# Whole fp32 products as the stationary operand of a CIN layer, with the next tile turned inside a group

**Profile.** One profiled execution on the slowest core, in us unless ns is written; L12 is line 12 of the kernel. 1 busy time (PEld: TensorE's weight loads), 2 busy tenths in 40 slices (PEclk: granted clock), 3 DMA queues, 4 the chain that ended last, 5 costly groups with the idle time before them and its releaser, 6 DMA issues.

```text
span 327.5 us, 3528 instructions
## 1 busy us (share of the span) xinstructions
PE 244.4 (75%) x1234; PEld 191.8 (59%) x1234; DVE 182.1 (56%) x233; ACT 153.3 (47%) x230; POOL 180.3 (55%) x160
## 2 busy tenths in 40 slices
PE   0899002269794086979993988999588979999997
PEld 0397002146372074748883865788477748888796
DVE  0768000279959036595773587594736795686200
ACT  1300031135657234563757465664845763656512
POOL 5777777778888777787888778888100000000000
PEclk9999655758967569677996999599969987999999
DMA  6911010376730016774200367630006663000000
GB/s 190 393 22 9 6 8 6 78 229 218 235 88 7 6 18 208 224 221 122 63 6 7 92 212 232 223 91 8 2 11 217 221 224 128 22 0 0 2 0 2
DMA packets 22082, 33.17 MB, mean 101 GB/s; under 512 B 5626, under 2 KB 8250, under 8 KB 21938
## 3 DMA queue, kind: packets, MB, share of 16 engines
q1 hardware_dynamic: 17074, 31.67, 28.7%
q0 software_dynamic: 4992, 1.29, 4.6%
HBM read 6.10 MB, written 0.00 MB: 19 GB/s over the span
## 4 chain that ended last, share of the span: by engine, by line
PE 41%; POOL 26%; issue 13%; ACT 9%; DVE 6%; DMA 4%; SPq 1%; ACTq 0%
POOL emb L289 26%; PE bank L628 9%; PE bank L618 6%; PE bank L592 5%; PE bank L593 5%; PE bank L596 5%; PE bank L580 3%; ACT z_sb L348 3%; ACT ext L309 2%; DVE right L458 2%; PE bank L602 2%; PE bank L645 2%; PE bank L610 2%; DMA left<-turned 1%; ACT prod_hi L333 1%
## 5 line engine op out<-in xcount | busy, mean ns | idle before, releaser
L289 POOL DMA_INDIRECT emb<-in_tbl,ids x156 | 180.1, 1154 | 50.0 <-issue 47.2
L333 ACT CAST prod_hi<-right 117x1024 fp32r<-117x1024 f32 x48 | 50.5, 1052 | 50.0 <-DVE right L458 40.8
L471 DVE TENSOR_TENSOR prod_lo<-right,prod_hi 117x1024 fp32r<-117x1024 f32 x48 | 58.4, 1216 | 6.7 <-ACT prod_hi L333 6.7
L592 PE MATMUL bank<-prod_hi,wr 117*128 117x512 f32 (+1 forms) x112 | 55.2, 493 | 7.2 <-ACT prod_hi L331 7.2
L458 DVE TENSOR_TENSOR right<-right,bank 117x1024 f32<-117x1024 f32 x48 | 57.8, 1210 | 2.7 <-DMA right<-turned 2.7
L618 PE MATMUL bank<-diag,x_sb 128*128 128x320 f32 x128 | 43.9, 460 | 13.4 <-ACT z_sb L348 13.3
L593 PE MATMUL bank<-prod_hi,wr 117*128 117x512 f32 (+1 forms) x112 | 48.8, 436 | 0.0
L580 PE MATMUL bank<-ident,ext 128*123 128x128 f32 x64 | 14.8, 426 | 44.8 <-ACT ext L311 44.8
L596 PE MATMUL bank<-prod_lo,wr 117*128 117x512 f32 (+1 forms) x112 | 41.6, 444 | 2.9 <-DVE prod_lo L468 1.5
L348 ACT COPY z_sb<-bank 128x320 f32<-128x320 f32 x64 | 41.2, 753 | 1.6 <-PE bank L618 1.6
L580 PEld LDWEIGHTS bank<-ident,ext 128*123 128x123 f32 x64 | 13.9, 326 | 46.2 <-issue 46.2
(11 more groups left out here) (61 smaller groups left out, 200.2 us busy)
## 6 DMA issues: line engine op xcount, KB each, us to landing
right<-turned SPq DMA_DIRECT2D x96, 234.0 KB
left<-turned SPq DMA_DIRECT2D x48, 78.0 KB
emb<-in_tbl,ids POOLq DMA_INDIRECT x156, 2.4
w<-in_w SPq DMA_DIRECT2D x1, 2496.0 KB, 9.0
wt<-in_wt SPq DMA_DIRECT2D x2, 512.0 KB, 10.3
right<-in_w SPq DMA_DIRECT2D x1, 448.0 KB, 3.4
right<-in_w_mirror SPq DMA_DIRECT2D x1, 448.0 KB, 4.2
ids<-in_ids SPq DMA_DIRECT2D x1, 78.0 KB, 2.2
```

Source lines behind the costliest of these rows:

```text
L289: nc.gpsimd.indirect_dma_start(out=emb[:, t % NE, f * D:(f + 1) * D], out_offset=None, in_=A[f"tbl_{f}"], in_offset=bass.IndirectOffsetOnA ...
L333: nc.scalar.copy(prod_hi[c % NH][0:R], right[right_index(c) % NR][0:R]).then_inc(s_hi, 1)
L471: nc.vector.tensor_tensor(prod_lo[c % NH][0:R], right[right_index(c) % NR][0:R], prod_hi[c % NH][0:R].bitcast(F32), ALU.subtract).then_inc ...
L592: nc.tensor.matmul(x, wr[0:r, k, 1, :], hi[0:r, n, :], start=(k == 0), stop=False)
```

**Old kernel.**

| | before |
|---|---|
| device time, median of 3 | 328.23 us (326.04 to 329.48) |
| profiled execution, own time | 329.7 us |
| its span in the profile | 327.5 us |
| mean granted TensorE clock | 0.844 of full speed |
| PE / weight loads (PEld) busy | 244.4 us (75%) / 191.8 us (59%) |
| VectorE / ScalarE busy | 182.1 us (56%) / 153.3 us (47%) |
| POOL busy | 180.3 us (55%) |
| chain that ended last, by engine | PE 41%, POOL 26%, issue 13%, ACT 9%, DVE 6%, DMA 4% |

**Computes.**

```python
e  = stack([tbl_f[ids[:, f]] for f in range(39)], axis=1)        # (512, 39, 16)
# layer 1: M0 = 39, mi = 39;  layer 2: mi = 128
z  = einsum('bmd,bnd->bdmn', X0, Xi).reshape(B, 16, 39 * mi)
Xi = einsum('bdp,po->bod', z, W)                                  # W0: (1521, 128), W1: (4992, 128)
z  = sum(concat([X1, X2], axis=1), axis=-1)                       # (512, 256)
h  = concat([z, dense_ctx], axis=1)
h  = maximum(h @ W_top1 + b_top1, 0); h = maximum(h @ W_top2 + b_top2, 0)
y  = h @ W_top3                                                   # (512, 1)
```

**Patch.** The products stay whole in fp32 and become the stationary operand of layer 1: for each of the 7 products, 4 matmuls of 128 product columns against the 128 columns of `wr`, which is now the sum of its two parts in fp32. The result comes out with samples on partitions, so the copy `take_x1t` and the second turn are gone, as are `split_hi` and `split_lo` and their buffers; `right` has 9 buffers instead of 6 and is released by layer 1. The next tile is turned after the third chunk (i == 2) of a tile's last group instead of ahead of the group, with the order of `interact`, `turn_e`, the `z` copies, the spreads and the multiplies changed to fit.

```diff
-NR = 6
-NH = 3
+NR = 9
...
     for q in range(GS):
-        out = out + (tile[q // GROUPS + 1] if turns_first(q) else []) + (group[q - 1] if q else [])
-    return out + group[GS - 1]
+        out = out + (z[q - 1][0:2] if q else []) + (tile[q // GROUPS + 1] if turns_first(q) else [])
+        out = out + (z[q - 1][2:4] if q else []) + e[q]
+    return out + z[GS - 1]
...
-        wr = sb("wr", [R, KT, 2, O], F32R)
+        wr = sb("wr", [R, KT, O])
...
                 if rc >= NR:
-                    sp.wait_ge(s_lo, right_chunk(rc - NR) + 1)
+                    sp.wait_ge(s_l1, right_chunk(rc - NR) + 1)
...
@@ ScalarE
-            def split_hi(c):
-                act.wait_ge(s_prod, c + 1)
...
-                    nc.scalar.copy(prod_hi[c % NH][0:R], right[right_index(c) % NR][0:R]).then_inc(s_hi, 1)
-            def take_x1t(q):
+            def take_x1(q):
                 act.wait_ge(s_l1, (q + 1) * CHUNKS)
-                nc.scalar.copy(x1t_sb[q % 2][:, :], x_bank(q)[:, :]).then_inc(s_x1t, 1)
-            def take_x1(q):
-                act.wait_ge(s_xt, q + 1)
...
                         if i == 0:
-                            take_x1t(q - 1)
-                        if i == 1:
                             take_x1(q - 1)
...
-                    if i == 0 and turns_first(q):
+                    if i == 2 and turns_first(q):
                         extend(q // GROUPS + 1)
                         take_turned_a(q // GROUPS + 1)
+                    if i == (2 if turns_first(q) else 1) and q < GS - 1:
+                        take_left(q + 1)
+                    if q > 0 and 1 <= i < 3:
+                        take_z(q - 1, 2 * i - 2)
+                        take_z(q - 1, 2 * i - 1)
@@ VectorE
-            def split_lo(c):
-                dve.wait_ge(s_hi, c + 1)
...
-                    nc.vector.tensor_tensor(prod_lo[c % NH][0:R], right[right_index(c) % NR][0:R],
-                                            prod_hi[c % NH][0:R].bitcast(F32), ALU.subtract).then_inc(s_lo, 1)
...
-                    late = turns_first(q) and i > 0
-                    if not late:
-                        multiply(c + 3)
-                    split_lo(c + 2)
-                    if i == 0 and turns_first(q):
+                    if q > 0 and i == 0:
+                        for j in range(SUB):
+                            spread(q - 1, j)
+                    if i == 1 and turns_first(q):
                         take_turned_d(q // GROUPS + 1)
...
-                    if late:
-                        multiply(c + 3)
+                    multiply(c + 3)
@@ TensorE
-                hi, lo = prod_hi[c % NH], prod_lo[c % NH]
-                pe.wait_ge(s_hi, c + 1)
+                pe.wait_ge(s_prod, c + 1)
                 for n, k in enumerate(tiles_of(i)):
-                    nc.tensor.matmul(x, wr[0:r, k, 1, :], hi[0:r, n, :], start=(k == 0), stop=False)
-                    nc.tensor.matmul(x, wr[0:r, k, 0, :], hi[0:r, n, :], start=False, stop=False)
-                pe.wait_ge(s_lo, c + 1)
-                for n, k in enumerate(tiles_of(i)):
-                    last = nc.tensor.matmul(x, wr[0:r, k, 0, :], lo[0:r, n, :], start=False, stop=(k == KT - 1))
+                    prod = right[right_index(c) % NR][0:r, n, :] if i else prod0[q % 2][:, :]
+                    for j in range(SUB):
+                        last = nc.tensor.matmul(x[:, j * O:(j + 1) * O], prod[:, j * P:(j + 1) * P], wr[0:r, k, :],
+                                                start=(k == 0 and j == 0), stop=(k == KT - 1 and j == SUB - 1))
                 last.then_inc(s_l1, 1)
...
             for q in range(GS):
-                if turns_first(q):
-                    turn_tile(q // GROUPS + 1)
                 for i in range(CHUNKS):
                     c = q * CHUNKS + i
-                    if q > 0 and i == 0:
-                        turn_e(q - 1)
                     layer1(c)
-                    if q > 0:
-                        if i == 1:
-                            turn_x1(q - 1)
-                        if i >= 2:
-                            interact(q - 1, 2 * i - 4)
-                            interact(q - 1, 2 * i - 3)
+                    if i == 2 and turns_first(q):
+                        turn_tile(q // GROUPS + 1)
+                    if q > 0 and 1 <= i < 3:
+                        interact(q - 1, 2 * i - 2)
+                        interact(q - 1, 2 * i - 1)
+                    if i == 3:
+                        turn_e(q)
```

More of the change, by code:

```diff
@@ L90, in turn_entries @@
     tile = [[("tile", t, b) for b in range(4)] for t in range(TILES)]
-    group = [[("e", q, 0)] + [("z", q, j) for j in range(SUB)] for q in range(GS)]
+    e = [[("e", q, 0)] for q in range(GS)]
+    z = [[("z", q, j) for j in range(SUB)] for q in range(GS)]
     out = tile[0]
     for q in range(GS):
-        out = out + (tile[q // GROUPS + 1] if turns_first(q) else []) + (group[q - 1] if q else [])
-    return out + group[GS - 1]
+        out = out + (z[q - 1][0:2] if q else []) + (tile[q // GROUPS + 1] if turns_first(q) else [])
+        out = out + (z[q - 1][2:4] if q else []) + e[q]
+    return out + z[GS - 1]
 def field(m):
@@ L137, in cin_tower @@
         right = [right_all[:, 2 * p:2 * p + 2, :] for p in range(NR)]
[L138 to L142, removed]
         x1_sb = [sb(f"x1_sb{p}", [P, SUB, O]) for p in range(2)]
@@ L155, in cin_tower @@
         spare = right_all[:, :, :].rearrange("p a b -> p (a b)")
-        spare_hi = prod_hi_all[:, :, :].rearrange("p a b -> p (a b)")
-        spare_lo = prod_lo_all[:, :, :].rearrange("p a b -> p (a b)")
         w0 = spare[:, 0:KT * O]
         w0_mirror = spare[:, KT * O:2 * KT * O]
-        w0_parts = spare_hi[:, 0:2 * KT * O].rearrange("p (k h o) -> p k h o", h=2, o=O)
-        place = [spare_lo[:, p * STEP * R:(p + 1) * STEP * R] for p in range(3)]
+        w0_parts = sb("w0_parts", [P, KT, 2, O], F32R)
+        place_all = sb("place", [P, 3, STEP * R], F32R)
+        place = [place_all[:, p, :] for p in range(3)]
         bank = [ctx.enter_context(nc.psum_tensor(f"bank{n}", [P, 512], F32)) for n in range(8)]
@@ L209, in cin_tower @@
         s_prod = sem("s_prod")
-        s_hi = sem("s_hi")
-        s_lo = sem("s_lo")
         s_l1 = sem("s_l1")
-        s_x1t = sem("s_x1t")
-        s_xt = sem("s_xt")
         s_x1 = sem("s_x1")
@@ L322, in take_left @@
                 nc.scalar.copy(ps_left[q % 2][0:R, :], left[q % NL][0:R, :]).then_inc(s_left_ps, 1)
-            def split_hi(c):
-                if c >= CH:
-                    return
-                act.wait_ge(s_prod, c + 1)
[L328 to L332, removed]
-                    nc.scalar.copy(prod_hi[c % NH][0:R], right[right_index(c) % NR][0:R]).then_inc(s_hi, 1)
-            def take_x1t(q):
+            def take_x1(q):
                 act.wait_ge(s_l1, (q + 1) * CHUNKS)
-                nc.scalar.copy(x1t_sb[q % 2][:, :], x_bank(q)[:, :]).then_inc(s_x1t, 1)
-            def take_x1(q):
-                act.wait_ge(s_xt, q + 1)
                 nc.scalar.copy(x1_sb[q % 2][:, :, :],
@@ L379, in _ @@
             act.wait_ge(s_placed, 2 * KT)
-            for k in range(0, KT, 2):
-                r = ROWS0 if k == 0 else R
-                nc.scalar.copy(wr[0:r, k, :, :], ps_place[k][0:r, 0:2 * O].rearrange("p (h o) -> p h o", h=2)).then_inc(s_wr_a, 1)
+            for k in range(KT):
+                r = R if k else ROWS0
+                nc.scalar.copy(wr[0:r, k, :], ps_place[k][0:r, 0:O]).then_inc(s_wr_a, 1)
             extend(0)
@@ L385, in _ @@
             take_left(0)
-            for c in range(2):
-                split_hi(c)
             act.wait_ge(s_wt, 16 * 4)
@@ L392, in _ @@
                     c = q * CHUNKS + i
-                    split_hi(c + 2)
                     if q > 0:
                         if i == 0:
-                            take_x1t(q - 1)
-                        if i == 1:
                             take_x1(q - 1)
-                    if i == 1 and q < GS - 1:
-                        take_left(q + 1)
-                    if q > 0:
[L402 to L407, removed]
-                    if i == 0 and turns_first(q):
+                    if i == 2 and turns_first(q):
                         extend(q // GROUPS + 1)
                         take_turned_a(q // GROUPS + 1)
+                    if i == (2 if turns_first(q) else 1) and q < GS - 1:
[3 more added lines that the diff above has]
+                        take_z(q - 1, 2 * i - 1)
                     before = layer2_part(c - 1) if c else None
@@ L420, in _ @@
                         take_y(mlp_tile(q - 1))
-            take_x1t(GS - 1)
-            for j in (2, 3):
-                take_z(GS - 2, j)
+            take_x1(GS - 1)
             take_y(TILES - 2)
-            take_x1(GS - 1)
             for j in range(SUB):
@@ L452, in multiply @@
                     dve.wait_ge(s_left_ps, q + 1)
+                    if q >= 2:
```

(46 more changed lines are left out.)

**Effect.** New time over old: 0.947, so faster.

The changed kernel takes 310.38 us (median of 4, 309.05 to 311.2) against 327.48 us: a ratio of 0.947, 95% interval 0.9406 to 0.9534. It is faster by about 17 us, where 290 us (276 to 304) was predicted.

The account below looks back on a forecast made before the run. The prediction took POOL's row gathers as the bound until about 115 us, then the groups. Last turn's end 223, loads 5, four groups 42 and tail 19.5 gave 290 us, range 276 to 304.

Parts of the forecast that it names:

- The first turn stays at 115.8 to 119.5, bound by gathers.: First next-tile turn: set by the row gathers on POOL, it was to stay at 115.8 to 119.5 us.
- The last gather is issued at 213.3, so the gathers allow the last turn's end at 223.: Last tile's turn: its last gather, issued at 213.3 us, is in by about 218, allowing the turn's end at 223.
- The forecast's own limit, 1 and 3.7 us on: Last turn's end as the gathers allow it: landing at 218, plus 1 and 3.7 us, gives 223 us.
- A whole fp32 product costs 0.11 us, so layer 1 falls from 4.8 to 3.1 us a group.: Layer 1 on TensorE: 28 fp32 products at 0.11 us take 3.1 us; with the second turn gone, 2.1 us less a group.
- The forecast's way to 337 us: Strongest slower case: TensorE at its lower clock throughout, fp32 pairs at twice the cost, groups 15 us; slower had chance 0.04.
- The turn behind three chunks saves nearly a group, once.: Turn moved behind three chunks of a tile's last group: nearly a group fewer follows each turn, once for the whole chain.
- 5 us for these loads: After the last turn: about 5 us for the fresh tile's loads, ahead of four groups at about 10.5 us each.
- The split's waits go, some 2 us a tile.: ScalarE and VectorE split between product and matmul goes: some 2 us of waits less in a tile's period.
- the two tile periods: First to last turn: each period falls from 61.5 to about 51 us, so 102 us after 119.5, ending at 222.
- the stretch from the last turn to the tail: After the last turn: about 5 us of loads and four groups at about 10.5 us, 47 us instead of 65.5.

**Why the prediction was wrong: a matmul at half its price, a limit taken for fixed, and a place that costs.**

**What made the kernel faster.** The 17 us are three parts: some 10 from the gathers on POOL, which the diff doesn't name, some 15 from the layer without its split, and some 8 lost by the new place of the turn. The first and the last were measured by runs of their own; the 15 are what is left. The gathers set when the second tile can start, and the subtraction of the split, two operands in SBUF, held a gather that met it to 1.96 us instead of 0.94. The split went, the gathers took 0.95 in the mean, and the first next-tile turn moved from 115.8 to 104.4 us. With only that subtraction's operand moved to PSUM in the old kernel's first tile, it took 318.2 us instead of 327.4; with such a subtraction put into the new kernel's first tile, 320.5 instead of 310.4. Both runs change the first tile alone; what the faster gathers of the later tiles are worth was not run.

**"The first turn stays at 115.8 to 119.5, bound by gathers."** The bound was right and the number wrong: the limit was read as fixed, though the page showed gathers of 1,154 ns in the mean and single ones of 0.94 and of 2 us. What stretched the long ones was an operation that the change removes. The Trainium skill, "SBUF — State Buffer", section "Who interferes with whom", says that a VectorE instruction with two SBUF inputs contends with a GpSimd instruction that reads SBUF; the trace agrees for these gathers (0.94 to 1.96 us). The same section infers that such a two-input operation doesn't stall the making of descriptors; that doesn't carry over to the indirect gathers measured here.

**"The last gather is issued at 213.3, so the gathers allow the last turn's end at 223."** The row was not the last gather. In the old kernel others follow it, up to this one:

```profile
229.60 0.94 POOL L289 DMA_INDIRECT emb<-in_tbl,ids  x1 [0.30 <-issue]
```

With the forecast's 2.3 us to land it is in at 232.8, and ScalarE's layout starts at 234.95. So it holds that the last turn didn't wait for gathers, but by 2 us and not by 17. The forecast's own limit, 1 and 3.7 us on, would have been 237.5 instead of 223, and its sum 304 instead of 290, had the gathers kept their pace. It was luck that this error didn't show: the gathers became faster, and in the new kernel the last one starts at 198.3 us.

**"A whole fp32 product costs 0.11 us, so layer 1 falls from 4.8 to 3.1 us a group."** This is the largest error of the forecast, and enough by itself to put the time out of the range. The rows read for that price count two records to a matmul: one call of line 637 stood in the trace as "x2" in 0.22 us. (The transposes of line 602, four calls in four records, do take 0.11 each; products don't.) So a matmul of 128 columns takes 0.224 us, and 28 take 6.3 us. Layer 1 with its second turn had taken 4.8 + 0.44 = 5.3 us; TensorE's work rose by 1.0 us a group where 2.1 less was forecast, 3.1 us a group or some 37 over the last twelve. With 16 of the 28 matmuls left in (3.6 us a group) the kernel took 282.5 us in one execution, 27.9 less and inside the range. The forecast's way to 337 us had such a price, but joined to the lower clock throughout; the price was so, the granted clock was 0.895 of full speed in the mean. The Trainium skill, "FP8 and Floating Point Precision", section "TensorE Precision Notes", gives true fp32 four passes; the trace agrees: the four matmuls of one product take 4 x 0.224 = 0.90 us, 3.9 times the 0.23 us of one fp32r matmul over the same 512 columns.

**"The turn behind three chunks saves nearly a group, once."** It did put three chunks ahead of the first turn, and 5.3 us were ahead there. They were given back within one group: nothing was left to run while the new tile's rows were copied and multiplied, and TensorE came out of that gap at a granted clock of 0.50. The prediction allowed 5 us for these loads; from the last turn's end to the close of its group it was 224.9 to 239.2, 14.3 us, with one wait of 6.2 and the MLP's 16 matmul records at 3.78 us instead of 2.05. With the turn put back ahead of the group, and the orders that go with it, the new arithmetic took 302.4 us: the place costs 8 us, and without that cost, too, the time would have come inside the range, near its upper end.

**"The split's waits go, some 2 us a tile."** Right in kind, and too small at first. Between the first two turns the old kernel's TensorE waited 10.1 us, 5.1 of them for ScalarE's copies of the layer-2 inputs, at a granted clock of 0.83; with whole products and the turn in its old place it waited 3.2, for none of those copies, at 0.96, and the stretch fell from 62.0 to 51.7 us. The next one fell from 61.1 to 58.3. In the last stretch, where the old kernel's TensorE was busy 62.1 of 65.5 us at 0.94, the same five groups took 65.6 us: where TensorE was already full, whole fp32 brought nothing. What remains after the gathers (10) and the place (8 the other way) is some 15 us for this. It is worked out from the other two (327.4 - 302.4 - 10); waits, clock and the heavier matmuls in it were not measured apart. Nor is it free of the gathers: with the turn put back the last turn ended at 217.8 us, while the old kernel's last gather was in only at 232.8, so some of these us could be had only because the later tiles' gathers became faster too.

**Why 290 was missed by 20.** The first turn came 11.8 us earlier than forecast, the two tile periods took 13.7 more, the stretch from the last turn to the tail 18 more. In that excess of 32 us stand the price of layer 1 (27.9 us for 12 of its 28 matmuls) and the place of the turn (8), less what the waits gave beyond the forecast. An unforeseen gain hid part of a larger error.

**What to carry to other kernels.**

Count a matmul's records against the calls in the code before taking a price from a row: fp32 ones come in pairs. A limit set by another engine is not fixed when the change removes work that overlaps it; look at what the slow cases of the limiting operation coincide with. Make sure that a row taken for the last of its kind is the last in the trace, and not in the stretch that was listed. Place a step that starts long loads where other work is left to cover them, since work done ahead of it is time borrowed, not won.

**What the runs showed of the hardware.**

- A gather issued on POOL took 0.94 us by itself and beside VectorE operations with one SBUF and one PSUM operand, and 1.96 us beside an fp32 subtraction of 117 x 1024 with both operands in SBUF. The slow gathers ended 0.81 to 0.83 us after the end of a subtraction of two SBUF operands, whether they had started up to 0.44 us ahead of it or within it: by these times they waited until it was done. Reading one operand from PSUM at the same duration (1.21 us) removed the delay.
- After TensorE had waited (2.7 and 1.6 us around a short burst), 16 records of layer 1 took 3.78 us at a granted clock of 0.50, the lower of its two levels (1.2 and 2.4 GHz); a few us later the same took 1.79 at 1.00. So the work behind these waits of 4.3 us took 2 us longer.
